# Two streams of sequences set half a course apart, each engine's program merged by planned places

## What was changed

The order inside one sequence is nearly kept. Each engine's program for the middle part becomes a generator `sequence(c, s)` for one sequence, in pieces, and each piece is preceded by `yield` of its place. `woven` merges the two streams' pieces by place when the program is built: stream 1's places are 219 later, and the next sequence of a stream is 438 later. The places choose only the order on an engine; nothing on the chip waits for them, and the waits on semaphores are the same. GpSimd's scatters of the turn before are issued one at a time.

```diff
+COURSE, SKEW = 438, 219
+        def lane(sequence, s):
+
+            for c in range(TURNS):
+                for at in sequence(c, s):
+                    yield COURSE * c + SKEW * s + at
+
+        def woven(sequence):
+
+            lanes = [lane(sequence, s) for s in S2]
+            due = {s: next(lanes[s]) for s in S2}
+            while due:
+                s = min(due, key=due.get)
+                due[s] = next(lanes[s], None)
+                if due[s] is None:
+                    del due[s]
...
 # TensorE
-            for c in range(TURNS):
+            def sequence(c, s):
...
-                for s in S2:
-                    transpose_x(s, 0)
-                for s in S2:
-                    transposed(s, 0)
-                    l2_down(s)
-                for s in S2:
-                    l2_up(s)
+                yield 2
+                transpose_x(s, 0)
+                yield 7
+                transposed(s, 0)
+                l2_down(s)
+                yield 9.5
+                l2_up(s)
...
                     for h in range(LH + 2):
                         if h < LH:
-                            for s in S2:
-                                l3_scores(s, L, h)
+                            yield at + 120 + 3.6 * h
+                            l3_scores(s, L, h)
                         if 0 < h <= LH:
-                            for s in S2:
-                                l3_turn(s, L, h - 1)
+                            yield at + 121 + 3.6 * h
+                            l3_turn(s, L, h - 1)
                         if h > 1:
-                            for s in S2:
-                                l3_values(s, L, h - 2)
+                            yield at + 122 + 3.6 * h
+                            l3_values(s, L, h - 2)
...
+            woven(sequence)
...
 # GpSimd
                 if c:
-                    for s in S2:
-                        scatter(STREAMS * (c - 1) + s, 1)
-                for s in S2:
-                    rsqrt(s, 1)
+                    for n in range(4):
+                        yield 40 + 10 * n
+                        scatter(STREAMS * (c - 1) + s, 1, (n,))
+                yield 85
+                rsqrt(s, 1)
```

More of the change, by code:

```diff
@@ L1056, in _ @@
+                transpose_x(s, 0)
[4 more added lines that the diff above has]
+                l2_up(s)
+                yield 16
+                pe.wait_ge(l2_split[s], l2_split.at(c))
+                pe.wait_ge(l2_vs[s], l2_vs.at(c))
+                stack(s, st_full)
+                yield 25
+                pe.wait_ge(st_in[s], st_in.at(c, 3))
                 for j in range(4):
-                    for s in S2:
-                        l2_scores(s, 0, j)
@@ L1059, in _ @@
-                for s in S2:
-                    l2_max(s, 0)
+                    yield 25 + 1.7 * j
+                    l2_scores(s, 0, j)
+                yield 32
+                l2_max(s, 0)
                 for i in range(4):
                     for j in range(4):
-                        for s in S2:
-                            l2_shifted(s, i, j)
+                        yield 34.5 + 10 * i + 1.7 * j
+                        l2_shifted(s, i, j)
                         if i < 3:
-                            for s in S2:
-                                l2_scores(s, i + 1, j)
+                            l2_scores(s, i + 1, j)
@@ L1068, in _ @@
                     if i < 3:
[L1069 to L1078, removed]
-                for L in range(2):
[L1080 to L1083, removed]
-                    for n in range(4):
[L1085 to L1090, removed]
+                        yield 42 + 10 * i
@@ new lines, in sequence @@
+                        l2_max(s, i + 1)
+                    yield 43 + 10 * i
+                    l2_values(s, i)
+                yield 75
+                sums(s, 4, "rows8", l2_ob, l2_dn)
+                yield 77.5
+                spread(s, 4, l2_rb, l2_bc)
+                yield 82
+                l2_out(s)
+                for L in range(2):
+                    at = 86 * L
+                    yield at + 88
+                    transpose_x(s, 1 + 2 * L)
+                    yield at + 90
+                    transposed(s, 1 + 2 * L)
+                    for n in range(4):
+                        l3_project(s, L, n)
+                    yield at + 107
+                    l3_project_v(s, L)
+                    yield at + 117
+                    l3_pair(s, L, 0)
@@ L1098, in _ @@
                         if h > 1:
-                            for s in S2:
-                                l3_values(s, L, h - 2)
+                            yield at + 122 + 3.6 * h
+                            l3_values(s, L, h - 2)
                         if h in L3_PAIR:
-                            for s in S2:
-                                l3_pair(s, L, L3_PAIR[h])
+                            l3_pair(s, L, L3_PAIR[h])
                         if h == 7:
-                            for s in S2:
-                                l3_o_turn(s, L, 0)
@@ L1107, in _ @@
[L1107 to L1133, removed]
+                            yield at + 149
@@ new lines, in sequence @@
+                            l3_o_turn(s, L, 0)
+                    yield at + 155
+                    l3_o_turn(s, L, 1)
+                    yield at + 156.5
+                    l3_out(s, L)
+                    yield at + 158.5
+                    transpose_x(s, 2 + 2 * L)
+                    yield at + 160
+                    transposed(s, 2 + 2 * L)
+                    l3_back(s, L)
+                    yield at + 164
+                    l3_normed(s, L)
+                    yield at + 165.5
@@ new lines, in sequence @@
+                    l3_ffn(s, L)
+                    yield at + 171.5
+                    l3_ffn_out(s, L)
+                yield 266
+                transpose_x(s, 5, l4_xnd)
+                yield 268.5
+                transposed(s, 5)
+                l4_project(s)
+                yield 273
+                pe.wait_ge(l4_split[s], l4_split.at(c))
+                pe.wait_ge(l4_vd[s], l4_vd.at(c))
+                stack(s, l4_stf)
+                yield 280
+                pe.wait_ge(l4_stin[s], l4_stin.at(c, 3))
@@ L1134, in _ @@
+                l4_halves(s)
                 for i in range(2):
                     for j in range(4):
[L1136 to L1163, removed]
@@ L1178, in _ @@
[L1178 to L1186, removed]
+                        yield 282 + 6.8 * i + 1.7 * j
+                        l4_scores(s, i, j)
+                    yield 290.3 + 6.8 * i
+                    l4_values(s, i)
@@ new lines, in sequence @@
+                yield 298.5
+                sums(s, 2, "rows16", l4_oin, l4_dn)
+                yield 300
+                spread(s, 2, l4_rb, l4_bc)
+                yield 302
+                l4_out(s)
+                yield 306.5
+                transpose_x(s, 6)
+                yield 308
+                transposed(s, 6)
+                l5_gates(s)
+                yield 316
+                l5_hidden(s, "h1", l5_hA, 4, l5_h0, None, (0,))
+                yield 319.5
+                l5_hidden(s, "h1", l5_hA, 4, l5_h0, None, (1,))
@@ new lines, in sequence @@
+                yield 327
+                l5_hidden(s, "h2", l5_hB, 6, l5_h1, l5_h1, (0,))
+                yield 330.5
+                l5_hidden(s, "h2", l5_hB, 6, l5_h1, l5_h1, (1,))
+                yield 338
+                l5_out(s)
+                yield 345
+                transpose_x(s, 7)
+                yield 347
+                transposed(s, 7)
+                l6_project(s)
+                l6_project_v(s, range(3))
+                yield 356
+                l6_project_v(s, (3,))
@@ new lines, in sequence @@
+                yield 359
+                l6_denominator(s)
+                for h in range(H3 + 2):
+                    yield 367 + 2.2 * h
+                    if h > 1:
+                        l6_values(s, h - 2)
+                    if h < H3:
+                        l6_scores(s, h)
+                yield 408
+                l6_out(s)
+                yield 416
+                transpose_x(s, 8)
+                yield 418
+                transposed(s, 8)
+                l7_logits(s)
@@ L1188, in _ @@
+                l7_shared_up(s)
+                yield 425
+                l7_shared_down(s)
+                yield 433
+                pe.wait_ge(l7_routed[s], l7_routed.at(c))
+                place(STREAMS * c + s, 1, P[s][0])
+            woven(sequence)
             for s in S2:
@@ L1425, in l7_silu @@
                         nc.scalar.activation(ex_g[s][:, n, :], P[s][1 + n][:, 0:256], ACT.Silu).then_inc(l7_sg[s], 1)
[L1427 to L1435, removed]
+                yield 3.8
+                keep_xT(s, 0)
@@ L1436, in _ @@
+                yield 8
+                l2_latent(s)
+                yield 17
+                keep_stacks(s)
```

(357 more changed lines are left out.)

87 lines of the change are left out of this document (1 added, 86 removed).

## What the kernel has to compute

```python
L0_attn   linear attention, 128 -> 3*128
L0_ffn    8 experts (128 -> 512 -> 128), tokens routed
L1_attn   latent attention, 16 heads of 8, rope
L1_ffn    2 x (local attention, 8 heads of 64, window 64; then gated GELU 341)
L2_attn   second-order Taylor attention, 8 heads of 16
L2_ffn    ternary gated FFN, 128 -> 512 -> 512 -> 128
L3_attn   causal attention, 16 heads, values 64 wide
L3_ffn    shared expert + 8 routed experts, top 2
```

## Where the time went without the edit

| | |
|---|---|
| time, median of 2 runs | 2075.53 us (2075.37 to 2075.69) |
| profiled execution | 2075.79 us, span 2074.0 us |
| TensorE matmul busy | 1528.6 us, 74% |
| VectorE, ScalarE, GpSimd busy | 1008.5, 844.3, 398.3 us |
| chain that ended last | PE 54%, DVE 20%, ACT 9%, POOL 6%, issue 6% |
| mean granted TensorE clock | 0.849 |

### One profiled run, no edit

The page is one execution under the profiler, slowest core; times in us unless marked ns, Lnnn a source line. Parts: engine busy times, 40 slices in busy tenths (PEclk is TensorE's granted clock), DMA queues, the critical chain, the costliest instruction groups (busy, mean ns, idle before and its releaser), DMA issues.

```text
span 2074.0 us, 28162 instructions
## 1 busy us (share of the span) xinstructions
PE 1528.6 (74%) x9958; PEld 1219.1 (59%) x9958; DVE 1008.5 (49%) x3000; ACT 844.3 (41%) x2458; POOL 398.3 (19%) x388
## 2 busy tenths in 40 slices
PE   5493968779778686787968667788686877877650
PEld 5383746657566474666656547575574756755650
DVE  4534565732546556523364766225556574144224
ACT  1032455643415356353334645424254564341220
POOL 2303051310011414100020432000205041001006
PEclk8696889879988888889979888799798988989895
DMA  8363000000000000000000000000000000000661
GB/s 345 127 221 139 1 1 1 1 1 1 0 3 8 1 1 1 1 1 0 1 11 1 1 1 1 1 1 1 11 1 1 1 1 1 1 1 18 216 179 56
DMA packets 36075, 70.48 MB, mean 34 GB/s; under 512 B 4960, under 2 KB 25056, under 8 KB 34912
## 3 DMA queue, kind: packets, MB, share of 16 engines
q1 hardware_dynamic: 32864, 62.39, 8.8%
q0 software_dynamic: 3072, 6.30, 0.9%
HBM read 49.40 MB, written 19.27 MB: 33 GB/s over the span
## 4 chain that ended last, share of the span: by engine, by line
PE 54%; DVE 20%; ACT 9%; POOL 6%; issue 6%; SPq 3%; DMA 3%; DVEq 0%; POOLq 0%; ACTq 0%
PE P L587 49%; DVE scr L488 2%; PE P L839 2%; DVE scr L1828 2%; POOL scr L2202 1%; ACT scr L1371 1%; DMA scr<-rows 1%; ACT scr L1333 1%; DVE scr L1821 1%; POOL rstd L2211 1%; DVE tiny L1756 1%; PE P L821 1%; ACT opr L1270 1%; DVE scr L1806 1%; POOL tiny L2225 1%
## 5 line engine op out<-in xcount | busy, mean ns | idle before, releaser
L587 PE MATMUL P<-scr 128*128 128x64 f32 (+4 forms) x2112 | 267.3, 351 | 11.8 <-ACT scr L1371 8.2
L587 PE MATMUL P<-opr 128*128 128x256 f32 (+1 forms) x896 | 211.9, 335 | 46.4 <-ACT opr L1277 34.0
L587 PE MATMUL P<-scr,resident 128*128 128x256 f32 (+2 forms) x1200 | 238.8, 355 | 0.3
L2211 POOL TENSOR_TENSOR rstd<-ve,const 128x2 f32<-128x2 f32 x64 | 45.7, 714 | 992.6 <-DVE ve L1693 970.1
L587 PEld LDWEIGHTS P<-scr 128*128 128x128 f32 (+2 forms) x2112 | 183.9, 154 | 65.1 <-issue 16.2
L587 PEld LDWEIGHTS P<-scr,resident 128*128 128x128 f32 (+1 forms) x1200 | 204.2, 201 | 25.8 <-issue 2.1
L587 PEld LDWEIGHTS P<-opr 128*128 128x128 f32 x896 | 161.3, 221 | 93.0 <-issue 71.3
L1838 DVE CUSTOM_DVE_ANT_0 scr<-P,const,tiny 128x128 f32<-128x128 f32 (+1 forms) x256 | 92.2, 413 | 98.0 <-PE P L587 97.9
L1333 ACT ACTIVATE scr<-scr,tiny 128x128 f32<-128x128 f32 (+1 forms) x256 | 113.4, 444 | 58.2 <-DVE tiny L1838 57.8
L2225 POOL TENSOR_TENSOR tiny<-tiny,const 128x8 f32<-128x8 f32 (+1 forms) x48 | 106.4, 2232 | 94.1 <-DVE tiny L1793 94.1
L587 PE MATMUL P<-opr,constr 128*128 128x256 f32 x512 | 107.7, 308 | 20.1 <-DVE scr L1747 18.9
(11 more groups left out here) (232 smaller groups left out, 2804.0 us busy)
## 6 DMA issues: line engine op xcount, KB each, us to landing
resident<-in_l SPq DMA_DIRECT2D x39, 384.0 KB, 3.0
resident<-in_l SPq DMA_DIRECT2D x23, 578.0 KB, 3.7
rows<-resident SPq DMA_DIRECT2D x4, 2688.0 KB, 29.7
scr<-rows SPq DMA_DIRECT2D x62, 64.0 KB, 3.8
rows<-scr SPq DMA_DIRECT2D x62, 64.0 KB, 3.4
resident<-in_l SPq DMA_DIRECT2D x1, 3114.0 KB, 11.3
resident<-in_l SPq DMA_DIRECT2D x1, 2816.0 KB, 18.5
small<-in_small SPq DMA_DIRECT2D x1, 2588.0 KB, 15.1
```

Source lines behind the costliest of these rows:

```text
L587: return pe.matmul(out_, lhsT, rhs, start=start, stop=stop)
L2211: g.tensor_tensor(rstd[s][:, :], ve[s][:, :], C("mhalf", 0, 2), ALU.pow).then_inc(rstd_ready[s], 1)
```

## A guess before measuring

TensorE was taken as the middle's busiest engine, 338 us of a 430 us turn. Two ends of 155 us plus 3.5 courses of 370 make 1605 in place of 1720, so 1960 us, range 1870 to 2060 (8 chances in 10).

## Timing with the edit

Change in run time: +8.4%.

The changed kernel takes 2251.26 us (2250.70 to 2251.81) against 2075.53 us: ratio 1.084, 95% interval 1.081 to 1.086. It is 176 us slower, where 115 us less had been forecast.

What follows compares the result with a forecast made beforehand.

Steps and rivals of the forecast that it cites:

- the course of 370 us: Middle part, both streams half a course apart: two sequences should steadily take 370 us in place of 430.
- 315 us of TensorE's work: Middle part, per course: TensorE's 338 us of work would come nearer 315, an estimate, if its clock stays up.
- 55 us for one stream's late pieces holding the other's: Middle part, per course: program order still lets one stream's late piece hold the other's; 55 us within the 370.
- its forecast of 1605: The middle part was to take 2 x 155 + 3.5 x 370 = 1605 us in place of 1720.
- The price of the ends: First and last half course of the middle run with one stream alone; 155 us taken for each.
- Two stretches of 155 us: One stream alone at either end of the middle: 85 us of TensorE work, at most 215 us, 155 taken.
- both streams come to the same weak spots together: Middle part: in step, both streams prepare queries and keys together, TensorE having 12.3 us of work in 25, clock 0.77.
- the two waits named: TensorE's two largest waits, 90 and 75 us, were said to come from both streams reaching the same weak spots together.
- Table loads: ScalarE, middle part: loads of 1.28 us no longer shared by two streams, perhaps 15 us more a course, mostly off the path.
- The other side: Merged order makes engines wait while other work is ready: course stays 430 us, middle 1815, time 2170; slower given 0.14.

## Looking back

### Why the prediction was wrong

**The main cause: the ends are paid and the steady course pays nothing back.** Call the middle the part in which the eight sequences go through the six layers in two streams, and a course the time in which each stream finishes one sequence. With half a course between the streams, the first 163.5 us and the last 167.2 us of the middle run with one stream alone. Together they do one sequence, for which two streams in step, each instruction issued for one and right after for the other, need 216.5 us: 114 us lost. In return a course with both streams should have become much shorter; it became longer, 450.0 us against 432.9. 114 + 3.5 x 17.1 = 174 us, the whole loss of the middle. The same merged program with no offset takes 2055.6 us, 196 us less, so the offset is the cause and not the new form of the program. Against that program, with its course of 427.7 us, the ends cost 117 us and 3.5 courses 78.

**The step that failed is the course of 370 us.** It was put together from 315 us of TensorE's work, if the clock stayed up, and 55 us for one stream's late pieces holding the other's. Measured are 361.1 us busy and 88.9 idle: the first term missed by 46 us, the second by 34. Over 3.5 courses that is 280 of the 301 us by which the middle, 1905.8 us, missed its forecast of 1605; the ends are the other 21.

**The price of the ends came out near, in part by luck.** Two stretches of 155 us were forecast, 163.5 and 167.2 were measured. The 155 was a choice between 85 us, the TensorE work of half a sequence, and 215; no row led to it. The 85 themselves became 103.8 and 117.7, at a granted clock of 0.77. With the offset cut from 219 places of the merged order to 86 (438 make a course), the two stretches came to 117.4 us, somewhat less than in proportion (130).

**That both streams come to the same weak spots together held for one of the two waits named, and its removal was no gain.** TensorE's wait for the rotated queries fell from 90.0 to 12.9 us. The second one named, for the normalised tokens, rose from 75.2 to 106.7. TensorE's idle time per course went only from 92.1 to 88.9 us, because waits came up elsewhere: those in the windowed-attention loop, whose heads pass from TensorE to VectorE to ScalarE and back, went from 16.4 to 137.5 us. Eight heads of both streams in step go through this loop in 26.9 us (from the first to the last of the maskings). One stream alone needs 20.1 us. Beside the other stream's end of the feed-forward layer and its next projections, one stream needs 32.7 us. That in step one head's latency was the other's working time fits these times, but the loop isn't the whole of it. With functions that need no table loads in place of Gelu, Silu, Tanh, Sin and Sigmoid, such a loop took 27.4 to 28.2 us, so some 5 us of its length go with the loads (the loops of the second windowed-attention layer stayed at about 32). And with an offset of 86 places, at which stream 0's second windowed-attention layer runs beside stream 1's first, the paired loop took 28 us in three of four turns and its waits nearly went, yet the course was 448 us: other waits took their place. The timeline of the kernel after, in such a loop (start, length, engine, line, tiles, and the wait before it):

```profile
1152.56 0.35 DVE L1857 CUSTOM_DVE_ANT_0 scr<-P,const,tiny 128x128 f32<-128x128 f32 x1 [2.08 <-PE P L604]
...
1153.76 0.49 ACT L1353 ACTIVATE scr<-scr,tiny 128x256 f32<-128x256 f32 x1
1153.79 3.71 PE L604 MATMUL P<-small,xT 128*128 128x512 f32 x6
...
1157.33 0.49 PE L856 MATMUL P<-const,scr 128*128 128x128 f32 x3
...
1157.86 0.56 DVE L1863 COPY scr<-P 128x384 f32<-128x384 f32 x1 [4.54 <-PE P L856]
```

The exponential starts at 1153.76 and lasts 0.49 us, but the transposes that need it (line 856) stand in program order behind 3.71 us of the other stream's projection, and VectorE waits 4.54 us for them. Moving two of these pieces, the transposes and the products behind them, later by a place or so in the merged order left TensorE's waits there as they were (62.9 and 45.8 us against 62.8 and 41.8), though the kernel became 10 us shorter.

**TensorE's work per course, 315 us forecast, is 361.** The same products were to become quicker at a higher clock. The mean granted clock is 0.87 over the middle before and 0.87 in the stretch with both streams after, so nothing was won there; but the low clock now falls on work. Four stretches in a row of the kernel after:

```profile
1130.00:1142.00 12.00, 12.00 (x53) 9.75 (x53) 7.85 (x10) 6.54 (x26) 8.04 (x6) 1.00 0.00 0
1142.00:1152.00 10.00, 5.83 (x42) 4.64 (x41) 4.26 (x18) 6.35 (x18) 0.70 (x1) 1.00 0.01 2
1152.00:1158.00 6.00, 6.00 (x19) 3.55 (x18) 0.90 (x5) 0.99 (x4) 0.00 (x0) 0.72 0.00 0
1158.00:1180.00 22.00, 14.95 (x82) 12.26 (x82) 12.92 (x39) 13.43 (x37) 0.00 (x0) 0.84 0.00 1
```

After a stretch with 5.83 us of work in 10 the clock falls to 0.72, and just then TensorE has six full microseconds. Before, a low clock of 0.77 lay on 25 us in which TensorE had only 12.3 us of work, beside 21.4 of VectorE and 20.4 of GpSimd. Weighing the granted clock of stretches of 4 us by TensorE's busy time in them gives 0.89 before and 0.86 in the steady stretch; in the stretches below 0.75 TensorE is busy 65% before and 90% after. One form fits this, the projection of the values in the last attention:

```profile
L604 PE MATMUL P<-small,xT 128*128 128x512 f32 x64 | 44.1, 828 | 0.0
```

Its mean was 599 ns before. How much of the 450 us is the clock and how much the order was not parted by a run, and stays open: extra products put ahead of TensorE's waits in the windowed-attention loop cost 115 us and did not raise the clock. With the table loads gone from both kernels, TensorE is idle 82.2 us a course apart and 91.9 in step, but busy 352.6 and 337.1: the course loses more in busy time than it gains in idle time.

**Table loads were under-rated.** They were counted as 15 us more a course, mostly off the path. There are 85 in the middle in place of 35, 77 of them while both streams run: 22 a course against 8.75, 17 us more. With functions that need no loads the steady course falls by 15.2 us, to 434.8, and the course in step by 3.9, to 429.0: about 11 of the 17 us by which the course was longer. The other 6, and why nothing at all was won, are the open part above. The Trainium skill, in "ScalarE: Activation LUTs", section "What ACT_TABLE_LOAD costs", gives about 1283 ns for the load and 2.66 us with the drain for every switch to another set. The rows agree on the load, 1283 ns. They show no drain: all 85 loads begin within 0.03 us of the end of the instruction before, and behind 58 of them the next instruction begins within 0.02 us; so 1.28 us a load is what counts here. In the time of the kernel a load cost 0.65 us (55 us for 85).

**The other side had been named.** That a late piece of one stream holds the other's, so that a course stays at 430 us, was given as the way to a slower kernel, with 1815 us for the middle and 2170 for the whole. The middle came out 91 us above that: 3.5 courses of 450.0 are 70 us more, the ends 21. The average load, 338 us of TensorE in a course of 430, had looked like room, and in this merged order it was none. Whether an order that lets a ready product pass a waiting one would find it was not tried.

### What to carry to other kernels

An offset between two streams has a sure price, the stretches in which one runs alone, here 331 us for what takes 216 in step. It pays only if the steady courses together win back that difference: here 114 us over 3.5 courses, 33 us each. Idle time of the busiest engine is not yet room: look at which loops may hide their latency behind their like in the other stream, and count what the streams share in step, here the table loads, before putting them apart. The Trainium skill's "Perfetto Trace Analysis", section "Optimization Strategy", says that interleaving regimes with different busiest engines may improve performance; here the longest wait of one regime did nearly vanish (90.0 to 12.9 us), and the course was 450.0 us against 432.9 all the same.

### What the runs showed of the hardware

The mean granted clock, 0.87 in both, hides what it falls on: in stretches of 4 us with a clock below 0.75 TensorE was busy 65% of the time in step and 90% with the streams apart, and the same work kept it busy 340.8 and 361.1 us a course. ScalarE's table load of 1.28 us is in part hidden: without 85 of them the kernel gained 0.65 us for each, without 35 of them in step 0.48. In both kernels a load begins right behind the instruction before it, within 0.03 us; after the change, behind 27 of the 85, ScalarE still waited 0.48 to 3.03 us for its input.
